# Layer 1 of a two-layer kernel reordered: keys, queries and values by turns, the middle of linear attention moved from GpSimd to VectorE, and the residual added by accumulating DMA

### What does this kernel compute?

```python
def _L1_attn_ref(x, W_qkv, W_out):
    q, k, v = jnp.split(x @ W_qkv.T, 3, axis=-1)     # (heads are 16 wide)
    q, k = elu(q) + 1.0, elu(k) + 1.0
    kv_cumsum = jnp.cumsum(k * v, axis=2)            # along the tokens
    k_cumsum = jnp.cumsum(k, axis=2)
    out = q * kv_cumsum / (q * k_cumsum + 1e-9)
    return out @ W_out.T * 16 ** (-0.5)

def _L1_ffn_ref(x, W0, bias0, W1, bias1):            # 256 -> 1024 -> 256
    D = gelu(x.astype(f16) @ W0.T + bias0).astype(f16)
    return (D @ W1.T + bias1).astype(f16)

xn = _layernorm(x)
x = x + _L1_attn_ref(xn) * silu(_L1_ffn_ref(xn))
```

### What was edited?

Everything of layer 1 after its first two products is laid out anew. Keys of both halves, then queries of both halves, then values (into the key banks) get two banks each for keys and queries; the transposes use the query banks. The quotient of a tile is finished in the next tile. Denominators, the refinement and low halves are instructions of VectorE, but for the last tile's denominators and low halves, which GpSimd makes, and there both are taken by halves of the tokens instead of the features. x is stored for the first three tiles at the start, and the products y are added in DRAM by accumulating DMAs that GpSimd issues. The small products that carried sums over a tile's edge are gone: a scan starts from the last column of the one before. The loops over tiles are unrolled. Functions whose body only changed names are left out.

```diff
-        qb, kb = k.turn_b, k.score_b
-        vb = bank(ctx, nc, "l1v")
+        kb = [k.score_b, bank(ctx, nc, "l1k")]
+        qb = [k.turn_b, bank(ctx, nc, "l1q")]
...
-        ln.banks = [bank(ctx, nc, "l1t")] * KD
+        ln.banks = qb
...
+        def part(t, c, i):
+            return t[:, :, i * CH // 2:(i + 1) * CH // 2] if c == LAST else t[:, i]
...
+                for c in range(LAST):
+                    sp.dma_start(out[c * CH:(c + 1) * CH, :].rearrange("(t p) d -> p t d", p=P),
+                                 k.x[:, c * (TPC * D):(c + 1) * (TPC * D)].rearrange("p (t d) -> p t d", d=D)).then_inc(x_out[c], 16)
...
+                def keys_queries(c):
+                    if c:
+                        e.wait_ge(ln.lo, nth(c, 1))
+                    for f in range(KD):
+                        if c:
+                            e.wait_ge(kv_done, nth(c - 1, f))
+                        if c or f:
+                            qkv_product(e, k, c, f, 1, kb[f], "k_made")
+                    for f in range(KD):
+                        if c or f:
+                            qkv_product(e, k, c, f, 0, qb[f], "q_made")
+                def values(c):
+                    for f in range(KD):
+                        e.wait_ge(kphi_done, nth(c, f))
+                        qkv_product(e, k, c, f, 2, kb[f], "v_made")
...
+                def norm(c):
+                    for kd in range(KD):
+                        e.wait_ge(qphi_done, nth(c - 1, kd))
+                        ln.transpose(e, c, kd)
...
+                for c in range(NCH):
+                    keys_queries(c)
+                    hidden(c, 0)
+                    hidden(c, 1)
+                    values(c)
+                    for m in range(2, 6):
+                        hidden(c, m)
+                    if c:
+                        attention_out(c - 1)
+                    for m in range(6, NM1):
+                        hidden(c, m)
+                    if c < LAST:
+                        norm(c + 1)
+                    ffn_out(c)
+                attention_out(LAST)
...
+                def reciprocals(c):
+                    for i in range(KD):
+                        s.wait_ge(dq_done, nth(c, i))
+                        nc.scalar.activation(part(lg, c, i), part(dq, c, i), ACT.Ln, bias=eps1[:, 0:1]).then_inc(ln_done, 1)
+                    for i in range(KD):
+                        s.wait_ge(ln_done, nth(c, i))
+                        nc.scalar.activation(part(rec, c, i), part(lg, c, i), ACT.Exp, scale=-1.0).then_inc(rec_done, 1)
...
+                for c in range(NCH):
+                    if c:
                         nc.scalar.preload_act_table_set("silu_and_others")
                         for h in range(TPC // 2):
                             silu(c - 1, h)
+                        nc.scalar.preload_act_table_set("natural_log_exp_and_others")
+                    exp_keys(c, 0)
+                    exp_keys(c, 1)
+                    if c:
+                        reciprocals(c - 1)
+                    exp_queries(c, 0)
+                    exp_queries(c, 1)
                     nc.scalar.preload_act_table_set("gelu_and_others")
+                    for m in range(NM1):
+                        gelu(c, m)
+                        if c and m in (1, 2):
+                            quotient_hi(c - 1, m - 1)
+                    if c < LAST:
+                        for kd in range(KD):
+                            ln.split_hi(s, c + 1, kd)
+                nc.scalar.preload_act_table_set("natural_log_exp_and_others")
+                reciprocals(LAST)
                 nc.scalar.preload_act_table_set("silu_and_others")
                 for h in range(TPC // 2):
+                    quotient_hi(LAST, h)
+                    silu(LAST, h)
...
+                def key_values(c, f):
+                    v.wait_ge(v_made, nth(c, f))
+                    v.wait_ge(kphi_done, nth(c, f))
+                    nc.vector.tensor_tensor(kv[:, f], kphi[:, f], kb[f][:, :], ALU.mult).then_inc(kv_done, 1)
+                def key_sums(c, f):
+                    if c:
+                        v.wait_ge(dq_done, nth(c - 1, f))
+                        v.wait_ge(kc_done, nth(c - 1, f))
+                    initial = kc[:, f, CH - 1:CH] if c % (T // CH) else 0.0
+                    nc.vector.tensor_tensor_scan(kc[:, f], ones[:, :], kphi[:, f], initial, ALU.mult, ALU.add).then_inc(kc_done, 1)
...
+                def excess(c, i):
+                    v.wait_ge(rec_done, nth(c, i))
+                    nc.vector.scalar_tensor_tensor(part(off, c, i), part(dq, c, i), ATT1_EPS, part(rec, c, i), ALU.add, ALU.mult).then_inc(off_done, 1)
+                def scaled_numerator(c, f):
+                    v.wait_ge(num_done, nth(c, f))
+                    nc.vector.tensor_tensor(num[:, f], num[:, f], rec[:, f], ALU.mult).then_inc(nrec_done, 1)
+                def quotient_lo(c, f):
+                    v.wait_ge(o_hi, nth(c, f))
+                    nc.vector.tensor_tensor(oT[:, LO, f], num[:, f], oT[:, HI, f], ALU.subtract).then_inc(o_lo, 1)
+                def denominator(c, f):
+                    v.wait_ge(kc_done, nth(c, f))
+                    v.wait_ge(qphi_done, nth(c, f))
+                    nc.vector.tensor_tensor(dq[:, f], qphi[:, f], kc[:, f], ALU.mult).then_inc(dq_done, 1)
+                def quotient(c, i):
+                    v.wait_ge(off_done, nth(c, i))
+                    v.wait_ge(nrec_done, nth(c, i))
+                    nc.vector.scalar_tensor_tensor(part(num, c, i), part(off, c, i), 2.0, part(num, c, i),
+                                                   ALU.subtract, ALU.mult).then_inc(quotient_done, 1)
...
+                def gated(c, h):
+                    v.wait_ge(silu_out, nth(c, h))
+                    v.wait_ge(s_done, c * TPC + (2 * h + 2))
+                    if c:
+                        v.wait_ge(y_out[c - 1][h], 16)
...
+                for c in range(NCH):
+                    if c < LAST:
                         ln.statistics(c + 1)
+                    features(c)
+                    if c:
+                        for f in range(KD):
+                            excess(c - 1, f)
+                            scaled_numerator(c - 1, f)
+                            quotient(c - 1, f)
+                    key_values(c, 0)
+                    key_values(c, 1)
+                    if c:
+                        quotient_lo(c - 1, 0)
+                    key_sums(c, 0)
+                    if c:
+                        quotient_lo(c - 1, 1)
+                    key_sums(c, 1)
+                    if c < LAST:
+                        denominator(c, 0)
+                        denominator(c, 1)
+                    if c < LAST:
                         ln.normalise(v, c + 1)
+                    if c == LAST:
+                        value_sums(c, 0)
+                        value_sums(c, 1)
+                    if c:
+                        gated(c - 1, 0)
+                        gated(c - 1, 1)
+                    if c < LAST:
+                        value_sums(c, 0)
+                        value_sums(c, 1)
+                        for kd in range(KD):
+                            ln.split_lo(v, c + 1, kd)
+                        numerator(c, 0)
+                        numerator(c, 1)
+                        if c == 0:
+                            v.wait_ge(b1_in, 16)
+                        ffn_half(c, 0)
+                        ffn_half(c, 1)
+                for i in range(2):
+                    numerator(LAST, i)
+                for i in range(2):
+                    excess(LAST, i)
+                    v.wait_ge(num_done, nth(LAST, i))
+                    nc.vector.tensor_tensor(part(num, LAST, i), part(num, LAST, i), part(rec, LAST, i), ALU.mult).then_inc(nrec_done, 1)
+                    quotient(LAST, i)
+                    ffn_half(LAST, i)
+                for h in range(TPC // 2):
+                    gated(LAST, h)
+                    v.wait_ge(y_done, nth(LAST, h))
+                    for t in range(2 * h, 2 * h + 2):
+                        at = (LAST * TPC + t) * D
...
+                def denominator(c, i):
+                    p.wait_ge(kc_done, nth(c, 1 if c == LAST else i))
+                    if c:
+                        p.wait_ge(off_done, nth(c - 1, 1 if c == LAST else i))
+                    p.wait_ge(qphi_done, nth(c, 1 if c == LAST else i))
+                    nc.gpsimd.tensor_tensor(part(dq, c, i), part(qphi, c, i), part(kc, c, i), ALU.mult).then_inc(dq_done, 1)
+                def residual(c, h):
+                    p.wait_ge(x_out[c], 16)
+                    p.wait_ge(y_done, nth(c, h))
+                    at = c * CH + 2 * h * P
+                    nc.gpsimd.dma_start(out[at:at + 2 * P, :].rearrange("(t p) d -> p t d", p=P),
```

(115 more changed lines are left out.)

230 lines of the change are left out of this document (33 added, 197 removed).

### What does the profiler show before the change?

The page is one execution under the profiler, slowest core; times in us unless marked ns, Lnnn a source line. Parts: engine busy times, 40 slices in busy tenths (PEclk is TensorE's granted clock), DMA queues, the critical chain, the costliest instruction groups (busy, mean ns, idle before and its releaser), DMA issues. The chain is left out here.

```text
span 655.7 us, 13709 instructions
## 1 busy us (share of the span) xinstructions
PE 595.5 (91%) x4416; PEld 403.5 (62%) x4416; DVE 511.6 (78%) x991; ACT 438.1 (67%) x1577; POOL 425.9 (65%) x407
## 2 busy tenths in 40 slices
PE   8898988769999999999999999999999888888894
PEld 3464554446777777677677677776777635454553
DVE  6746454577888888988988888888888678888787
ACT  3646545567777777778777777777777355848481
POOL 3031001788888888888888888888887143656552
PEclk9998989999999999999999999999999999999998
DMA  9977435011001001001001001001000000010001
GB/s 295 235 127 81 48 33 64 3 24 25 9 17 24 8 16 24 8 16 24 8 16 24 8 16 24 8 16 24 0 16 17 1 9 1 0 33 0 32 1 64
DMA packets 27130, 23.00 MB, mean 35 GB/s; under 512 B 16352, under 2 KB 21984, under 8 KB 26976
## 3 DMA queue, kind: packets, MB, share of 16 engines
q0 software_dynamic: 2880, 8.39, 9.1%
q1 hardware_dynamic: 24224, 14.27, 8.5%
HBM read 22.92 MB, written 2.10 MB: 38 GB/s over the span
## 5 line engine op out<-in xcount | busy, mean ns | idle before, releaser
L1011 POOL TENSOR_TENSOR pr<-pr,rden 128x512 f32<-128x512 f32 x64 | 66.6, 1041 | 50.9 <-DVE rden L919 50.9
L817 ACT ACTIVATE sq<-proj 128x128 bf16<-128x128 f32 x256 | 67.4, 278 | 45.2 <-PE proj L661 45.2
L676 PE MATMUL outb<-wo,cT 128*128 128x256 f16 x768 | 94.4, 273 | 2.3 <-DVE cT L883 2.3
L661 PE MATMUL proj<-wq,xnT 128*128 128x512 f16 x384 | 93.3, 379 | 1.8 <-PEq L288 1.8
L830 ACT ACTIVATE pr<-score_k,nmax 128x128 f32<-128x128 f32 x256 | 91.8, 392 | 3.0 <-DVE nmax L893 3.0
L676 PEld LDWEIGHTS outb<-wo,cT 128*128 128x128 f16 x768 | 74.0, 98 | 23.2 <-DVE cT L883 8.2
L1000 POOL TENSOR_TENSOR m<-m,l1xn 128x512 f32<-128x512 f32 x64 | 81.4, 1272 | 1.8 <-DVE l1xn L872 1.8
L1003 POOL TENSOR_TENSOR m<-m,ss 128x512 f32<-128x512 f32 x64 | 66.6, 1041 | 5.0
L810 ACT ACTIVATE qT<-turn_q 128x512 f16<-128x512 f32 x64 | 38.2, 597 | 42.9 <-PE turn_q L732 42.9
L1001 POOL TENSOR_TENSOR ss<-ss,mhalf 128x4 f32<-128x4 f32 x64 | 65.3, 1020 | 0.0
L830 ACT ACTIVATION_READ_ACCUMULATOR pr<-score_k,nmax 128x1 f32 x256 | 59.5, 232 | 0.0
(11 more groups left out here) (168 smaller groups left out, 1405.1 us busy)
## 6 DMA issues: line engine op xcount, KB each, us to landing
vwin<-vown SPq DMA_DIRECT2D x32, 128.0 KB, 2.2
x_sb<-in_x SPq DMA_DIRECT2D x4, 512.0 KB, 7.7
wq<-in_wq POOLq DMA_DIRECT2D x4, 512.0 KB, 8.8
wo<-in_wo POOLq DMA_DIRECT2D x4, 512.0 KB, 12.3
wf<-in_wf POOLq DMA_DIRECT2D x4, 512.0 KB, 9.2
kT<-kT SPq DMA_DIRECT2D x14, 128.0 KB, 2.7
x<-x_sb SPq DMA_DIRECT2D x3, 512.0 KB, 2.9
gu_raw<-in_wgu SPq DMA_DIRECT2D x2, 512.0 KB, 5.7
```

Of the source, the lines that this page charges most:

```text
L661: mm = e.matmul(bk[:, :], k.xnT[:, xs, kd, tokens(u)], w[:, ws, kd, cols], start=(kd == 0 and i == 0), stop=(kd == KD - 1 and i == 2))
L676: mm = e.matmul(out_b[u.b][:, 0:D], cT[:, cs, h].rearrange("p w q -> p (w q)"), k.wo[:, ws, u.g * G + h, :], start=(u.g == 0 and h == 0 an ...
L817: r = nc.scalar.activation(sq[:, u.par, h], bk[:, h * DH:(h + 1) * DH], ACT.Square, accum_out=ss[:, u.g, h:h + 1])
L1011: nc.gpsimd.tensor_tensor(pr[:, u.g], pr[:, u.g], rden[:, u.g].unsqueeze(2).broadcast_to([P, 4, P]), ALU.mult).then_inc(normed, 1)
```

### How long did it take before?

| what | value |
|---|---|
| median time | 656.33 us |
| time of the profiled execution | 657.86 us |
| its span | 655.7 us |
| granted TensorE clock, mean | 0.991 of full speed |
| busy: PE, DVE, ACT, POOL | 91%, 78%, 67%, 65% of the span |
| first layer-1 exponential | 527.85 us |
| first key product of tiles 1, 2, 3 | 552.05, 583.21, 614.28 us |
| last MLP product of tile 3 begins (7.16 us long) | 635.66 us |
| two other waits of TensorE in tile 1, for a GELU (at 559.52 us) and for the gated product (at 574.51 us) | 0.94 and 0.37 us |
| a table load of ScalarE | 1.28 us |
| busy of 560 to 580 us: PE, DVE, ACT, POOL | 18.32, 18.51, 14.24, 12.34 us |

### Faster or slower?

The kernel now needs 1.3% less time.

The changed kernel takes 649.27 us in the median of 4 runs (646.72 to 651.58) against 656.62 us (4 runs): 7.35 us less, a ratio of 0.9873 with the 95% interval 0.984 to 0.9906. The profiled execution is the shortest of the four, 646.72 us with a span of 644.5 us; two of the others show a mean granted TensorE clock of 0.989 instead of 0.995 and took 650.75 and 651.58 us. The kernel before was profiled in an execution of 657.86 us. So the two spans (655.7 and 644.5) differ by more than the medians do.

A forecast was written before the change was run, and what follows sets the result against it. TensorE was taken to bound layer 1's middle tiles. Savings of 2.6 us (two middle tiles), 1 (first) and 4 (last) sum to 7.6; a little off for semaphore hops and accumulating stores gave 649.3 us, range 643 to 656.

The forecast's parts named there:

- two middle tiles: Layer 1's middle tiles: about 1.3 us saved in each, 2.6 us for the two.
- the first tile: Layer 1's first tile: 1 us saved, since keys and queries of one half are there already.
- That TensorE sets the pace of a middle tile: Middle tile of layer 1: TensorE is the bound, waiting 3.7 of 31.16 us, so perfect order gives under 4 us.
- The walk through the new queues: Middle tile: TensorE still waits about 1 us for GELUs and 1.7 us before the attention product; about 30 us a tile.
- VectorE close under TensorE, at 26 us: Each tile: VectorE gains 5.4 us of passes, loses about as much stretching; 26 us of work against TensorE's 27.
- Three table loads for five: ScalarE loads three tables instead of five, 2.6 us less.
- The last tile at 37.5 us: Last tile: denominators on GpSimd, logarithms on ScalarE during the MLP's second product; end after 37.5 instead of 41.4 us, 4 saved.
- The accumulating stores: Last gated products wait for these stores; a little taken off the gain for this and semaphore hops.
- The strongest other way: VectorE becomes the bound, tiles grow 1 to 2 us, last products wait for a store: near 661 us; slower by over 1%: 0.10.

### Why was the prediction right, and where its terms were off?

The prediction said 649.3 us and the median is 649.27, but its parts are not that exact. It summed 2.6 us for two middle tiles, 1 for the first and 4 for the last, 7.6 in all. In the two profiles the middle tiles give 3.8 (1.90 and 1.86), the first 2.6, the last 3.0: 9.4. Another 1.84 us of the profiles' difference lie before layer 1. The medians differ by only 7.35 because the profiles were not taken of median executions: that of the changed kernel took 646.72 us, the shortest of its four (the others 647.80 to 651.58, the slow end with a lower granted clock), and that of the kernel before 657.86, above its median of 656.62. The agreement to a tenth is luck of such offsets; sign and size are not.

**The main cause** differs between the tiles. In the middle tiles, which give 3.8 of the 9.4 us, two things pay only together: GpSimd's passes made by VectorE, and an order in which VectorE makes the next tile's input in time. GpSimd had five passes for each half of the features (denominator, added constant, two products, low half); four went to VectorE, and the constant was folded into one of them and into the logarithm's bias. With the new order but GpSimd's passes left there the two middle tiles took 33.4 us each, against 31.1 before and 29.2 in the changed kernel. With all five passes moved and the old order kept they took 30.90 and 32.40 us, and the kernel 656.86. And of the order one instruction does most: in that last kernel, making the second low half of the next input ahead of three moved passes and a bias addition brought 656.86 down to 651.29 us, with middle tiles of 28.96 and 28.94. What this one line is worth with GpSimd's passes left in place was not tried; the waits it could take away there are 1.10 and 1.02 us. In the first tile, 2.6 us, the passes alone gave 1.2 us and the order alone 0.4 (22.77 and 23.63 us against 24.01 before and 21.39 with both).

The last tile, 3.0 us, gains by its own new arrangement: its numerators start 0.46 us after the MLP's last product has begun, and before the change the last one started 6.99 us after it. With the new order and GpSimd's passes left there for the first three tiles the last tile took 37.15 us; with the passes moved in the old order it took 42.20, and 41.42 before the change. How the 3.0 us divide between denominators by GpSimd, logarithms by ScalarE and the split by halves of the tokens stays open. One end is known: with exact reciprocals of the whole tile, 6.70 us of VectorE's time where the kernel before had 3.49, it went from 38.44 to 41.40 us.

**That TensorE sets the pace of a middle tile** held. At full granted clock its busy time there is 27.3 to 27.5 us in each kernel, and a tile is that plus the waits; in tiles with a lower clock behind a wait it is about 29.0. In tile 1:

| kernel | waits of TensorE (us) | sum | 27.4 + sum | measured |
|---|---|---|---|---|
| before | GELU 0.94 and 1.30, gated 0.37, low half of input 1.10 | 3.71 | 31.1 | 31.16 |
| changed | GELU 0.68, low half of quotient 1.30 | 1.98 | 29.4 | 29.26 |
| passes moved alone | GELU 0.94 and 0.48, gated 0.15, low half of input 1.88 | 3.45 | 30.9 | 30.90 |
| with the low half earlier | GELU 0.94 and 0.48, gated 0.16 | 1.58 | 29.0 | 28.96 |

**The walk through the new queues** gave waits of 1 us for GELUs and 1.7 us ahead of the attention product, about 30 us a tile. They were 0.68 and 1.30, so 29.26. This term was mis-sized by 0.6 us a tile. So was the first tile: 1 us was forecast, 2.6 measured. It was counted as if it gained only from keys and queries. In fact the old first tile also waited 2.84 us for a GELU, which stood behind a reciprocal that had waited 3.20 us for GpSimd's denominator; the new one waits 0.24 us in all.

**VectorE close under TensorE, at 26 us**: it is busy 23.98 us in tile 1, after 26.42 before, with three instructions more. What it lost in stretching, with the four small passes that carried the sums over the edge (1.50 us), is more than what it took over. Where GpSimd's denominators run beside the four normalising passes those take 4.79 us, and 1.38 us alone; a scan takes 2.77 us beside a GpSimd pass and 1.25 alone. A product that reads one operand from PSUM took its 0.67 us beside a GpSimd pass all the same. The Trainium skill states the rule behind this on the page "SBUF — State Buffer", section "SBUF: two separate sides": a GpSimd instruction and a VectorE instruction with two SBUF inputs or in a 2-port mode need the same port pair; whichever starts first has it for its whole instruction, and the other one blocks. With this rule the traces agree.

**Three table loads for five** was told as 2.6 us less on ScalarE. The loads were not among TensorE's waits in a middle tile: with two loads more in the run of GELUs tile 1 took 29.27 instead of 29.26 us, and a kernel with all five had 28.96. Tiles 2 and 3 of the run with two loads more did grow, by 1.66 and 1.65 us, with the same waits and a lower granted clock; whether the loads bring that on stays open. In the first tile they count: there the two loads cost 3.47 us with the low clock that followed. A load took 1.28 us, and the next activation started 1.30 us after the load's start. The Trainium skill, page "ScalarE: Activation LUTs", section "What ACT_TABLE_LOAD costs", adds a drain of about 1.38 us to each switch; the traces here do not show one, and the measurement decides.

**The last tile at 37.5 us** was 38.44: the size was off by about 1 us. Of the mechanism, reciprocals by logarithm and exponential off VectorE's queue while the MLP's product runs, the run with exact reciprocals bears out that they matter; that the two old reciprocals were the loss is not shown. The walk missed that GpSimd's denominators run beside VectorE's value sums (3.40 us for two that take 2.33 alone), with a wait of TensorE of 0.57 us for the gated product behind them (0.37 before), and that a GpSimd low half stretches the second scaled numerator from 0.68 to 1.64 us.

**The accumulating stores**, feared as a wait at the end, are neither cost nor gain: with the residual on GpSimd again the kernel took 648.71 us.

**The strongest other way** was VectorE as the bound, 661 us. It was a real danger: in the old order the same passes on VectorE made the next input late (656.86 us), by place in the queue and not by their sum, 26.94 us in a tile of 30.90.

### What carries over to other kernels?

An engine that is not the bound still has one instruction in each turn that the bound engine waits for: find it in the waits of the bound engine, and put it early in its own queue. Moving work off a slow engine paid nothing here while that instruction stayed behind the moved work; one line moved up was then worth 5.57 us. Before counting on fewer table loads or fewer passes, write the tile as bound work plus waits. And cut a run's time by tiles before calling a part worthless: the new order without the moved passes took as long as the kernel before, because it lost 4.6 us in two tiles and gained 4.3 in the last.

### What did the runs show of the hardware that was not expected?

Waits of TensorE can cost twice. Behind a wait of 2.33 us the 64 products of the MLP took 8.49 instead of 7.15 us, at a mean granted clock of 0.67 and 0.74. Behind one of 1.88 us the granted clock was 0.77 and 0.70 for 6 us. Over 2 us of another such stretch it was 0.50, the lower of TensorE's two levels of 1.2 and 2.4 GHz; the means between are then stretches that were partly at that level. In the kernel before the same is seen at the end, where TensorE waited 4.34 us and 12 products then took 2.54 us; they took 1.48 us in the changed kernel behind waits of 0.55 and 1.76 us. So the wait alone does not say it: one attention product behind a wait of 1.24 us took 4.46 us in one run and 2.79 us in another. Executions of the changed kernel with a mean clock of 0.995 took 646.72 and 647.80 us, those with 0.989 took 650.75 and 651.58; that such stretches make the difference is likely but was not traced, as only one execution of each kernel was profiled.

Layer 1 begins 1.84 us earlier in the changed kernel's profile (526.20 against 528.04 us), though layer 0 computes the same. The first query product of layer 0 already starts at 152.42 instead of 154.06 us. Before it, between 55 and 60 us, the kernel before shows a granted clock of 0.69, the changed one 1.00. The changed kernel has one small load less at the start. But the kernel with the passes moved and the low half earlier still has that load and shows 1.00 there too, so the load alone does not bring the dip; the cause stays open.
